# Linear-attention context summed strip by strip with a running maximum, queries projected first

### What is the reference?

```python
# tokenizer: 16 batches, 56 x 56 tokens, 256 channels, 8 heads, windows of 4 x 4
qkv = xt @ w1.T + b1
attn = softmax(Q @ K.T / scale + pos_emb + masks)
h = (attn @ V) @ w2.T + b2
h = concatenate([cls_tok, h])                 # 3137 tokens
# linear attention on layernorm(h), 4 heads of 32
xn = rmsnorm(x, g_pre)
q, k, v = split(xn @ w_qkv, 3)
k = concatenate([mk, k]); v = concatenate([mv, v])   # 4 memory entries
q = softmax(q, axis=-2) * SCALE               # over the 32 of a head
k = softmax(k, axis=-1)                       # over all tokens
context = einsum('bhdn,bhen->bhde', k, v)
out = einsum('bhde,bhdn->bhen', context, q)
h = h + rmsnorm(out @ w_out + b_out, g_out)
# then the selected tokens go through the feed-forward layer
```

### What was edited?

The keys of one strip go to `kst` (two buffers). Each turn takes their maximum, updates the negated running maximum `nk`, exponentiates the strip against it, transposes it in two pieces, and multiplies it with the values, which carry a column of ones so that the sum of the exponentials comes out as column 32. VectorE adds that to the running sum `acc`, scaled by `al`, the exponential of the change of the maximum. The class token and the memory entries give the starting values `nk0` and `acc0` once, in the setup. At the end of a batch the sum is transposed into `ctxT`. The class token's part, which is the same in every batch, is no longer appended to the keys. In the strip loop the queries are now projected first (into `P_QV`) and the keys second (into `P_K`).

```diff
@@ schedule
-        return {2: {"kmax"}, 3: {"c0"}, 4: {"c1"}, 5: {"c2"}, 6: {"c3"}}.get(i, set())
+        return {4: {"c1"}, 5: {"c2"}, 6: {"c3"}}.get(i, set())
@@ helpers
+        def old_limit(s):
+            return nk0[:, 0:1] if s % NWR == 0 else nk[:, 1 - s % 2:2 - s % 2]
+        def old_sum(s):
+            return acc0[:] if s % NWR == 0 else acc[:, 1 - s % 2, :]
+        def context_sum(pe, keys, values, start, stop):
+            for h in range(4):
+                c = slice(32 * h, 32 * h + 32)
+                ins = nc.tensor.matmul(P_K[c, 256:256 + KV], keys[:, c], values[:, h, :], start=start, stop=stop)
+            return ins
@@ scalar, strip loop
                     if "proj" in on:
-                        at(act, "k_ps", F)
+                        at(act, "q_ps", F)
...
-                            ins = nc.scalar.activation(klin[:, e, m, :], P_QV[:, m * STEP:(m + 1) * STEP], ACT.Identity,
+                            ins = nc.scalar.activation(qlin[:, e, m, :], P_QV[:, m * STEP:(m + 1) * STEP], ACT.Identity,
...
                     if "proj" in on:
-                        at(act, "q_ps", F)
+                        at(act, "k_ps", F)
...
-                            ins = nc.scalar.activation(qlin[:, e, m, :], P_K[:, m * STEP:(m + 1) * STEP], ACT.Identity,
+                            ins = nc.scalar.activation(klin[:, e, m, :], P_K[:, m * STEP:(m + 1) * STEP], ACT.Identity,
...
-                    p = part(on)
-                    if p is not None:
-                        act.wait_ge(S["ctx_m"], b)
-                        nc.scalar.activation(kT[:, PIECES[p]], kT[:, PIECES[p]], ACT.Exp, bias=nkmx[:, 0:1],
-                                             accum_out=ksum[:, p:p + 1]).then_inc(S["ctx_e"], 1)
+                    if "tq" in on:
+                        s = F - 4
+                        at(act, "km_d", s)
+                        at(act, "k_cp", s)
+                        nc.scalar.activation(kst[:, e, :], kst[:, e, :], ACT.Exp, bias=nk[:, e:e + 1]).then_inc(S["ke_d"], 1)
+                        at(act, "ac_d", s - 2)
+                        nc.scalar.activation(al[:, e:e + 1], old_limit(s), ACT.Exp, bias=nk[:, e:e + 1], scale=-1.0)\
+                            .then_inc(S["al_d"], 1)
@@ scalar, after upper_x
-                    if p is not None:
-                        keys_out(b, CHUNKS[p][:2])
+                    if "tq" in on:
+                        s = F - 4
+                        at(act, "kt_ps", s)
+                        at(act, "c_ps", s - 1)
+                        nc.scalar.activation(kN[:], P_K[0:TT, 0:256], ACT.Copy).then_inc(S["kn_d"], 1)
...
-                    if p is not None:
-                        keys_out(b, CHUNKS[p][2:])
...
-                        nc.scalar.activation(vst[:, ds(i3 * 2, 2), :], p_lin3[:, :, 128:256], ACT.Copy)\
+                        o = 1 - e
+                        at(act, "c_ps", s - 2)
+                        nc.scalar.activation(vst[:, 8 * o:8 * o + 8, 0:32].rearrange("p (t h) d -> p t h d", t=2),
+                                             p_lin3[:, :, 128:256].rearrange("p t (h d) -> p t h d", d=32), ACT.Copy)\
...
-                        nc.scalar.activation(kT[:, ds(i3 * STEP, STEP)], P_LK[:, 0:STEP], ACT.Copy)\
+                        at(act, "kt_ps", s - 2)
+                        nc.scalar.activation(kst[:, o, :], P_LK[:, 0:STEP], ACT.Copy)\
@@ tensor, strip loop
-                        project(e, 2, P_QV, "k_ps")
+                        project(e, 0, P_QV, "q_ps")
...
-                        at(pe, "qb", F - 1)
-                        project(e, 0, P_K, "q_ps")
+                        at(pe, "k_lin", F - 1)
+                        at(pe, "ac_d", F - 5)
+                        project(e, 2, P_K, "k_ps")
...
-                        at(pe, "k_lin", F)
+                        at(pe, "qb", F)
                         project(e, 4, P_QV, "v_ps")
...
+                    if "tq" in on:
+                        s = F - 4
+                        at(pe, "ke_d", s)
+                        at(pe, "ac_d", s - 1)
                         if "proj" in on:
+                            at(pe, "k_lin", F)
+                        for t in range(2):
+                            ins = nc.tensor.transpose(P_K[0:TT, t * 128:(t + 1) * 128], kst[:, e, t * TT:(t + 1) * TT], ident[:])
+                        ins.then_inc(S["kt_ps"], 1)
                     mix(F, on)
...
                         lin_qv(pe).then_inc(S["lin_ps"], 1)
-                    if p is not None:
-                        pe.wait_ge(S["ctx_n"], b * 8 - 4 + 4 * p)
+                    if "tq" in on:
+                        s = F - 4
+                        at(pe, "kn_d", s)
+                        at(pe, "v_cp", s)
+                        for t in range(2):
+                            ins = context_sum(pe, kN[:, t * 128:(t + 1) * 128], vst[:, 8 * e + 4 * t:8 * e + 4 * t + 4, :],
+                                              t == 0, t == 1)
+                        ins.then_inc(S["c_ps"], 1)
...
                         lin_k(pe).then_inc(S["lk_ps"], 1)
@@ vector, strip loop
+                    if "c1" in on:
+                        last = b * NWR - 1
+                        at(dve, "ac_d", last)
+                        link(dve, nc.vector.transpose(accT[:], acc[:, last % 2, 0:32]), S["ctx_c"], b * 5 - 4)
...
+                            ins = nc.vector.tensor_copy(ctxT[c, c], accT[c, :])
...
+                    if "tq" in on:            # after o_nat
+                        s = F - 4
+                        at(dve, "k_cp", s)
+                        link(dve, nc.vector.tensor_reduce(kmx[:], kst[:, e, :], AX, ALU.max), S["km_c"], s + 1)
+                        at(dve, "km_d", s - 1)
+                        at(dve, "al_d", s - 1)
+                        nc.vector.tensor_scalar(nk[:, e:e + 1], kmx[:], -1.0, old_limit(s), ALU.mult, ALU.min)\
+                            .then_inc(S["km_d"], 1)
...
-                    if "kmax" in on:
...
-                        nc.vector.tensor_reduce(kmx[:, 0:1], kT[:, 0:(NWR - 1) * STEP], AX, ALU.max)\
-                            .then_inc(S["ctx_c"], 1)
...
+                    if "tq" in on:            # last but the class token's copy
+                        s = F - 4
+                        at(dve, "c_ps", s)
+                        at(dve, "al_d", s)
+                        at(dve, "ac_d", s - 1)
+                        nc.vector.scalar_tensor_tensor(out=acc[:, e, :], in0=old_sum(s), scalar=al[:, e:e + 1],
+                                                       in1=P_K[:, 256:256 + KV], op0=ALU.mult, op1=ALU.add)\
+                            .then_inc(S["ac_d"], 1)
```

More of the change, by code:

```diff
@@ L151, in attention_program @@
         tbh = sb("tbh", [128, 4, 2, BLK], BF16)
-        kT = sb("kT", [128, KCOL]); kcst = sb("kcst", [128, 1 + NMEM])
-        vst = sb("vst", [TT, 2 * NWR + 1, HID]); kN = sb("kN", [TT, 2, 4 * 128])
+        KV = 33
+        kT = sb("kT", [128, KC * (6 * 128 + 3 * HID)]); kcst = sb("kcst", [128, 1 + NMEM])
+        kst = kT[:, 0:2 * STEP].rearrange("p (e t) -> p e t", e=2)
+        vst = sb("vst", [TT, 16, KV]); vcst = sb("vcst", [1 + NMEM, 4, KV]); kN = sb("kN", [TT, 2 * 128])
         w1T = kT[:, 0:KC * 6 * 128].rearrange("p (k f n) -> p k f n", k=KC, f=6)
         wlin = kT[:, KC * 6 * 128:KC * (6 * 128 + 3 * HID)].rearrange("p (k n) -> p k n", k=KC)
-        kmx = sb("kmx", [128, 2]); nkmx = sb("nkmx", [128, 1]); ksum = sb("ksum", [128, 2]); ktot = sb("ktot", [128, 1]); krc = sb("krc", [128, 1])
+        kmx = sb("kmx", [128, 1]); nk0 = sb("nk0", [128, 1]); nk = sb("nk", [128, 2]); al = sb("al", [128, 2])
+        acc0 = sb("acc0", [128, KV]); acc = sb("acc", [128, 2, KV]); accT = sb("accT", [128, 32]); ktot = sb("ktot", [128, 1]); krc = sb("krc", [128, 1])
         ctxT = sb("ctxT", [128, 128]); Mw = sb("Mw", [128, C]); boq = sb("boq", [128, C])
@@ L174, in attention_program @@
         S = {}
-        steps = dict(tensor="q_ps k_ps v_ps sc_ps pt_ps pv_ps ot_ps w2_ps tx_ps lin_ps lk_ps tq_ps o2_ps".split(),
-                     scalar="qb k_lin sm_e p_t o_t xnt v_cp k_cp qm_e q_t o2_q xn_d s1_d xh_d x2_d bs_d".split(),
-                     vector="vb sm_s sm_p o_n ln_v v2_d ln_s qm_s qm_d u_d w_dn r2_n ol_d xl_d".split(),
+        steps = dict(tensor="q_ps k_ps v_ps sc_ps pt_ps pv_ps ot_ps w2_ps tx_ps lin_ps lk_ps tq_ps o2_ps kt_ps c_ps".split(),
+                     scalar="qb k_lin sm_e p_t o_t xnt v_cp k_cp qm_e q_t o2_q xn_d s1_d xh_d x2_d bs_d ke_d al_d kn_d".split(),
+                     vector="vb sm_s sm_p o_n ln_v v2_d ln_s qm_s qm_d u_d w_dn r2_n ol_d xl_d km_d ac_d".split(),
                      gpsimd="ln_p or_p r2_p qc_h qc_d xs_d h2_d".split())
-        for n in sum(steps.values(), []) + ("or_c x_ld0 x_ld1 w_ld ini sm_c ln_c qm_c o2_c st_d0 st_d1 ctx_m ctx_e ctx_t "
```

(131 more changed lines are left out.)

9 lines of the change are left out of this document (removed).

### What did one profiled run look like?

The page is one execution under the profiler, slowest core; times in us unless marked ns, Lnnn a source line. Parts: engine busy times, 40 slices in busy tenths (PEclk is TensorE's granted clock), DMA queues, the critical chain, the costliest instruction groups (busy, mean ns, idle before and its releaser), DMA issues. The chain is left out here.

```text
span 4728.0 us, 129831 instructions
## 1 busy us (share of the span) xinstructions
PE 4129.0 (87%) x46573; PEld 3931.7 (83%) x46797; DVE 3488.6 (74%) x10519; ACT 2630.3 (56%) x6598; POOL 2090.5 (44%) x3261
## 2 busy tenths in 40 slices
PE   5999999989999999989989989973119999999999
PEld 5988888888898888888888889872119999999998
DVE  5677878777787787878878878774486666666665
ACT  2567777776777777767767777764002222222222
POOL 1134445444454444444545445445004555555554
PEclk9999999999999999999999999995559999999999
DMA  2234445344444444544444444432002222222222
GB/s 66 60 62 84 86 80 94 75 81 83 81 92 81 84 86 81 90 76 83 88 78 90 82 83 93 80 68 61 18 23 41 44 44 44 44 44 44 44 44 39
DMA packets 326023, 321.75 MB, mean 68 GB/s; under 512 B 104916, under 2 KB 318584, under 8 KB 325240
## 3 DMA queue, kind: packets, MB, share of 16 engines
q1 hardware_dynamic: 234136, 212.30, 24.7%
q0 software_dynamic: 37616, 51.37, 6.7%
q10 hardware_dynamic: 53760, 51.39, 3.9%
HBM read 83.43 MB, written 128.89 MB: 45 GB/s over the span
## 5 line engine op out<-in xcount | busy, mean ns | idle before, releaser
L70 PE MATMUL bank<-xph,aw1h 128*128 128x224 f32 x2688 | 783.2, 291 | 7.7 <-POOL xpl L480 6.5
L1425 ACT ACTIVATE hT<-p_h,b 128x256 f32<-128x256 f32 x784 | 328.7, 471 | 824.4 <-PE p_h L72 823.9
L71 PE MATMUL bank<-xpl,aw1h 128*128 128x224 f32 x2688 | 746.5, 278 | 0.6 <-issue 0.6
L72 PE MATMUL bank<-xph,aw1l 128*128 128x224 f32 x2688 | 745.4, 277 | 0.0
L480 POOL TENSOR_TENSOR xpl<-xw,xph 128x448 fp32r<-128x448 f32 x225 | 288.5, 1282 | 885.4 <-ACT xph L532 828.8
L70 PEld LDWEIGHTS bank<-xph,aw1h 128*128 128x128 f32 x2688 | 522.8, 195 | 10.9 <-POOL xpl L480 6.7
L494 POOL TENSOR_TENSOR h<-ou,s 112x512 f32<-112x512 f32 x224 | 286.9, 1281 | 544.1 <-DVE qs L893 472.8
L71 PEld LDWEIGHTS bank<-xpl,aw1h 128*128 128x128 f32 x2688 | 523.7, 195 | 2.7 <-issue 2.3
L72 PEld LDWEIGHTS bank<-xph,aw1l 128*128 128x128 f32 x2688 | 523.7, 195 | 0.0
L70 PE MATMUL p_h<-xh,w1h 128*128 128x256 f32 x1568 | 445.5, 284 | 4.6 <-DVE xl L63 4.6
L70 PE MATMUL p_y<-w2h,hth 128*128 128x256 f32 x1568 | 448.6, 286 | 0.0
(11 more groups left out here) (282 smaller groups left out, 14296.1 us busy)
## 6 DMA issues: line engine op xcount, KB each, us to landing
xw<-in_xw SPq DMA_DIRECT2D x225, 224.0 KB
kblk<-klin SPq DMA_DIRECT2D x896, 56.0 KB
vblk<-vlin SPq DMA_DIRECT2D x896, 56.0 KB, 2.0
x_scratch<-x SPq DMA_DIRECT2D x224, 224.0 KB
out_h<-bs ACTq DMA_DIRECT2D x224, 224.0 KB
w_scratch<-wsv SPq DMA_DIRECT2D x224, 0.9 KB
xg<-x_scratch,ix POOLq DMA_INDIRECT x196, 2.8
out_h<-ym,ix POOLq DMA_INDIRECT x196, 3.9
```

The lines of the kernel that those rows point to most:

```text
L70: nc.tensor.matmul(out, sh, mh, start=start, stop=False)
L71: nc.tensor.matmul(out, sh, ml, start=False, stop=False)
L72: return nc.tensor.matmul(out, sl, mh, start=False, stop=stop)
L1425: ins = nc.scalar.activation(hT[:, hb, :], P_H[n][:, m * 256:(m + 1) * 256], ACT.Gelu_apprx_tanh, bias=b1[:, hb:hb + 1])
```

### How long did it take before?

| | before |
|---|---|
| median of 3 runs | 4754.27 us (4725.28 to 4763.56) |
| profiled execution, its own time | 4729.79 us |
| its span | 4728.0 us |
| TensorE matmul / weight load busy | 87% / 83% of the span |
| VectorE / ScalarE / GpSimd busy | 74% / 56% / 44% |
| granted TensorE clock, mean of the span | 0.95 |
| last copy of keys into `kT` (end of the strip loop) | starts at 3185.6 us |
| VectorE idle before `xnl`, 1000 to 2956 us (139 strips) | 77.3 us, of it 68.7 for ScalarE's copy to `xnh` |
| TensorE idle before the attention matmuls (line 705), same stretch | 78.4 us, of it 65.0 for ScalarE's copy to `pT` |

### Did it help?

The kernel now needs 2.6% less time.

The changed kernel takes 4607.85 us (median of 4 runs, 4601.24 to 4622.70) against 4742.36 for the kernel before on the same chip: ratio 0.974 with an interval of 0.971 to 0.977, 135 us less. On another chip the pair gave 4607.64 and 4722.92 us, ratio 0.975 (0.972 to 0.979). The profiled executions, 4728.0 and 4600.0 us long, differ by 128.

The account below looks back on a forecast made before the run. TensorE, which hardly rests, was taken to bound the strip loop: 8.6 us of context cost goes, strips take 13.0 + 0.5 = 13.5 us, a batch 189 instead of 195.8, 109 us less in all: 4645 us, range 4550 to 4765.

Parts of the forecast that it names:

- The burst: TensorE's two context strips, 21.5 and 18.6 us, against 13.0 average: context costs 14.1 us a batch, 226 us in all.
- 5.5 of products: Context products on TensorE, 28 transposes and 112 small matmuls: 5.5 us a batch that remains, 0.4 us in each strip.
- 8.6 of exponentials, copies and disordered waits: Rest of the context cost per batch: half-batch exponentials, copies between transposes and disordered waits, 8.6 us, all to go.
- the maximum's 3.18 us: VectorE's maximum per batch, 3.18 us, counted as work VectorE loses when weighing it as rival limit.
- The price of a transpose: Context transposes on TensorE: 1.09 / 8 = 0.14 us each, 28 a batch.
- that of a small matmul: Small context matmuls on TensorE: 0.46 / 32 = 0.014 us each, 112 a batch.
- the 0.5 us a turn that was predicted: Context work added to each strip: 0.4 us of products plus perhaps 0.1 for broken streams, 13.0 to 13.5 us.
- VectorE as the rival limit: Strip loop: VectorE gains about 0.8 us on 11.0, so 11.8 of 13.5 us; fits with little room; no chance given.
- The later copy to `xnh`: ScalarE's two new exponentials stand ahead of the copy VectorE awaits: 0.6 us more a strip, mostly absorbed.
- That the keys' DMAs would just land in time: Block-diagonal key DMAs start about 2 us later; five microseconds cover four issues of 0.6 and landing near 2.
- the strongest way to the other side: Late xnh copy, VectorE work and late key blocks: 1.5 us in 224 strips, about 4870 us; slower by over 1% 0.13.

### Why was the prediction right, and which steps missed?

The prediction was 109 us less; measured were 135 and, on a second chip, 115. The direction and the range held. Several terms were mis-sized, one step was wrong and the clock was left out; that the total came out near is partly luck, as misses cancelled.

**The main cause held.** The kernel is faster because the work on the context of a whole batch no longer comes as a burst at the batch's end. With the strip-wise sum alone, the projections in their old order, the kernel runs at 0.965 of the time before, 165 us less on that chip. The new order of the projections gives none of it: by itself it runs at 1.004.

**The burst was sized at 14.1 us a batch; against the usual turn it was 17.6.** The prediction took TensorE's two context turns, 21.5 and 18.6 us from scores to scores, less twice the mean of the other twelve, 13.0. But the usual turn is 12.45 us, and the mean held one more disturbed turn, of 15.2 us. With both put right, 21.5 + 18.6 + 15.2 - 3 x 12.45 = 17.9. Counted on VectorE, from one sum over `qex` to the next, the same burst shows as 15.4, 18.1, 18.7 and 15.2 us in turns 2 to 5, which is 17.6 too many. In the changed kernel 3.4 us of that are left in these four turns. So 14.2 went, about what was predicted: the two misses cancelled, and that is luck.

**VectorE's maximum over 2912 keys was on the path, which the prediction did not say.** It split the 14.1 us into 5.5 of products, which stay, and 8.6 of exponentials, copies and disordered waits, which go; the maximum's 3.18 us it counted only as work that VectorE is rid of. They lay inside its 21.5 us: that turn takes 21.7 us on average, and 18.0 with the maximum cut to 8 columns in the kernel before (on that chip 20.8 with only the exponentials cut). That cut alone gave 52 us, 1.1% (37 to 66 us). The maximum hid behind a wait of TensorE for ScalarE's copy to `pT`, which fell from 65.0 us in 139 turns to 25.5 in about as many.

**The price of a transpose was read rightly, that of a small matmul at half.** The prediction divided 0.46 us by 32 records of the trace and charged 112 small matmuls a batch. But each of them leaves two records (3712 in the trace for 1856 in the program). So they take 224 x 0.014 = 3.1 us a batch and not 1.6, and the products 7.1 and not 5.5. With 21 of the 29 tiles left out of the old kernel, 5.3 us of TensorE's work a batch, it gained 4.6 (3.0 to 6.3). Spread over the strips they cost less than the 0.5 us a turn that was predicted, although they are more work: the usual turn rose only from 12.45 to 12.78 us. In the undisturbed turn before TensorE was busy 11.4 of 12.45 us, so there was room beside them. Taken alone, 0.33 instead of 0.5 us a strip is 38 us more gain in 224 strips.

**The exponentials were named as part of the 8.6 us.** With nearly all of their columns left out the old kernel gained 0.3%, about 1 us a batch of 2.6. In the first context turn 1.1 to 1.2 us of 1.5 did go at equal clock, but the clock was low in 14 of 15 such turns instead of 10 and took a part back.

**A remainder stays open.** By the single runs a batch loses 3.2 us with the maximum, 1 with the exponentials and some 6 with all products (4.6 for three quarters of them), and regains 14 x 0.33 = 4.6 in the strips; the strip-wise sum alone won 165 / 16 = 10.3. So 10.3 + 4.6 - 10.2 = 4.7 us a batch are not accounted for. The intervals of the four runs, if independent, make about 2.7 either way of that. The rest of the clock's share, below, can be 0.8. The four parts may help each other when they go together, and the order of ScalarE's copies in the context turns and the two waits at the batch's close are candidates; no run took these by themselves.

**VectorE as the rival limit: right.** Its additions were put at 0.8 us a turn, on 11.0. The maximum of a strip takes 0.376, the limit 0.214 and the sum 0.244 us, 0.83 in all, and the engine is busy 11.3 us in a turn of 12.9.

**The later copy to `xnh`, expected to be mostly absorbed: right.** The two exponentials that now stand ahead of it on ScalarE take 0.48 and 0.29 us, somewhat more than the 0.6 estimated. VectorE's wait for the copy even fell, from 68.7 us in 139 turns to 34.7 in 147, and TensorE had no wait for `xnl`, which follows it, in those turns.

**That the keys' DMAs would just land in time: this step failed.** Projecting the keys second starts their block-diagonal copies about 2 us later. The prediction gave them five microseconds, for four issues of 0.6 us and a landing near 2, and put no cost on it. In the changed kernel TensorE waited for them before the scores, 59.7 us in 147 turns, where it was 12.2 in 139. SyncE issued, and TensorE waited, in this turn of the changed kernel:

```profile
1492.46 2.41 SPq L473 DMA_DIRECT2D kblk<-klin  x4
```

```profile
1499.82 0.96 PE L702 MATMUL bank<-kblk,qlin 128*32 128x128 f32 x25 [1.71 <-issue]
```

Four issues took 2.4 us as predicted, and the time at hand was 7.4 - 1.7 = 5.7 us, no less than predicted. But the scores could start only 7.4 us after the first issue, 5.0 after the end of the last, where the landing was put at 2. In the first turn of the loop, where little else moves, the distance from the first issue is 4.2 us. The profile has 2.0 us as the median landing of `vblk`, a copy of the same size; a median says little where four copies must all have landed in every turn. Why the landing took 5.0 us here is not shown. With the keys first the wait is gone and the kernel is one per cent faster, some 45 us by the ratios on different chips, half of the 0.41 x 224 = 91 us that the wait adds up to. The order also costs at the loop's start: the first three scores waited 3.7, 3.3 and 1.7 us, where they had waited 2.0, 2.2 and 0.4. That is 4.2 of the 7.9 us by which the loop's start is later, which the prediction did not have; with the keys first it is only 1.2 us later, so nearly all of the 7.9 comes with the order.

**Slower by 1.5 us in every strip, the strongest way to the other side,** which the prediction added up from the late copy to `xnh`, VectorE's new work and the late key blocks, did not come: of the three only the key blocks are seen to cost anything.

**The clock has a share, which the prediction left out.** In the kernel before, the clock granted to TensorE dips in the context turns of most batches. The first of them, with the same work each time, takes, but for one, 16.4 us at a mean clock of 1.00, 18.0 at 0.91 and 19.4 at 0.84, so one dip costs 1.4 to 1.6 us. The span of each turn times what its clock lacks of 1.00, summed over the turns from 14 on, is 42 us before and 2 after in the two profiled executions, which lie 128 us apart. An estimate from these is that up to 40 of the 128 us came back through the clock. With the strip-wise sum and the keys first the same sum is 0, with only the maximum cut 12, with only the exponentials cut 46, and in a second profile of the changed kernel 15. The dips go with the burst, and mostly with the maximum, whose wait makes TensorE idle 2.76 us just ahead of the dip in the batch shown. That idle time does not settle it alone, as in another batch the clock stayed at 1.00 after 2.75 us.

### What carries over to other kernels?

In a software pipeline whose bounding engine is full in the usual turn, compare odd turns with the usual length and not with the mean, place by place in the period: the mean hides the bumps that a change would remove. A long instruction on an engine with time to spare can still cost its full length, as the 3.18 us maximum did here, when other engines' short steps stand behind it in order; cut into pieces and spread over the turns it cost far less. Count how many records of the trace one instruction of the program leaves before taking a price from them, and compare turns at equal granted clock. Before moving a producer later, follow the longest way out of it (here projection, copy, four DMA issues, landing, scores) and compare the slack with the slow landings and not with the median; and when two edits come together, time each alone, as here the second took back about a quarter of what the first gave.

### What did the runs show of the hardware?

Running the same kernel before, three chips gave medians of 4742, 4668 and 4723 us. The spread of 1.6% is more than half of the effect under study.

TensorE's clock fell within the context turn that follows a 2.76 us idle stretch. From 1430 to 1432 us the granted clock was 0.50, the 1.2 GHz level, and the matmuls of the projection (128x224) started every 0.21 us; from 1434 us it was 1.00 again, the 2.4 GHz level, and they started every 0.11 us. The engine was busy without a break in between.

One of the program's fp32 matmuls of the context, 32 columns wide, leaves two records in the trace (3712 for 1856); one of its fp32 transposes leaves one (448 for 448).

The exponential of a single column on ScalarE takes 288 ns and that of 224 columns 480 ns:

```profile
L630 ACT ACTIVATE kT<-kT,nk 128x224 f32<-128x224 f32 x147 | 70.6, 480 | 0.0
...
L632 ACT ACTIVATE al<-nk 128x1 f32<-128x1 f32 x147 | 42.4, 288 | 0.0
```

So the rescaling factor of the running maximum, 128 numbers, costs 60% of the strip's whole exponential. The slope, (480 - 288) / 223 = 0.86 ns a column, is near what the Trainium skill states on the page "ScalarE: Activation LUTs", section "Step-by-step: what each stage is for": 0.833 ns an element for every function.

VectorE's own list ran in order around the 3.18 us maximum, as the timeline of turn 2 shows: the statistics behind it began at 1424.23 us, as the maximum ended (1421.13 + 3.18 = 1424.31). The Trainium skill, page "DVE: scalar operands, raw-bit mode, write accounting and state across instructions", section "5. Flops that outlive an instruction", says the same of this engine's queue, that it is one in-order queue.

The landing of one and the same set of four DMAs of 56 KB varied: from the first issue to the scores that waited for it, 4.2 us passed in the first turn and 7.4 us in a later one.
